# Conditioning products with the modulation weights stationary instead of the conditioning vectors

### What does this kernel compute?

```python
# layer 0: Wc is (1024, 3072); t, c are (8, 512)
cond = jnp.concatenate([t, c], axis=-1) @ Wc + bc
a1, g1, be1, a2, g2, be2 = jnp.split(cond[:, None, :], 6, axis=-1)
h = _layernorm(x, ln1_g, ln1_b) * (1.0 + g1) + be1
...
x = x + a1 * attn
h = _layernorm(x, ln2_g, ln2_b) * (1.0 + g2) + be2
...
x = x + a2 * h
# layer 1: ada_W is (512, 3072)
mod = jax.nn.silu(t_emb) @ ada_W + ada_b
shift_msa, scale_msa, gate_msa, shift_mlp, scale_mlp, gate_mlp = jnp.split(mod, 6, axis=-1)
```

### Which lines change?

The roles in the product are swapped: 128x128 blocks of the modulation weights are the stationary operand, the 8 conditioning columns the moving one. A vector takes 4 blocks of features times 8 (layer 0) or 4 (layer 1) blocks of the contraction, and the result stands in PSUM as 128 x 32, in the place and order where the transposes had put it. The copies to SBUF, their two row buffers, the transposes and two semaphores are gone; the bias additions wait for the products. The twelve vectors take 288 matmul instructions where they took 72.

```diff
@@ VectorE
-            def copy_mod(i):
+            def evacuate_mod(i):
+
 
                 dve.wait_ge(modw_done, i + 1)
-                for x in range(len(MOD_LOADS[i])):
-                    c = mod_vectors(i) + x
-                    since(dve, mod_t, c - 1)
-                    dve.tensor_copy(MOD_ROWS[c % 2], PS[0:B, mod_bank(i, x), :]).then_inc(mod_rows, 1)
-
-            def evacuate_mod(i):
-
-
                 for x, blk in enumerate(MOD_LOADS[i]):
-                    dve.wait_ge(mod_t, mod_vectors(i) + x + 1)
...
@@ TensorE
                 for x in range(vectors):
-                    for k in range(kn):
-                        mm = pe.matmul(PS[0:B, mod_bank(i, x), :], (CT if i < 6 else ST_)[:, k, :], w[:, k, x, :], start=k == 0, stop=k == kn - 1)
+                    for f in range(KC):
+                        for k in range(kn):
+                            mm = pe.matmul(PS[:, mod_bank(i, x), B * f:B * f + B], w[:, k, x, P * f:P * f + P], (CT if i < 6 else ST_)[:, k, :],
+                                           start=k == 0, stop=k == kn - 1)
                 mm.then_inc(modw_done, 1)
-
-            def transpose_mod(i):
-
-                for x in range(len(MOD_LOADS[i])):
-                    c = mod_vectors(i) + x
-                    pe.wait_ge(mod_rows, c + 1)
-                    for f in range(KC):
-                        mm = pe.transpose(PS[:, mod_bank(i, x), B * f:B * f + B], MOD_ROWS[c % 2][:, P * f:P * f + P], ID_F[0:B, 0:B])
-                    mm.then_inc(mod_t, 1)
```

More of the change, by code:

```diff
@@ L158, in build @@
         VEC_ROWS = F[0:104, 8704:8832]
-        MOD_ROWS = [F[0:B, 11264:11776], F[0:B, 11776:12288]]
         GATE_ROWS = sb("gate_rows", [KC * B, P])
@@ L196, in build @@
         modw_ld, modw_done = [sem("mod_weights_0"), sem("mod_weights_1")], sem("mod_products")
-        mod_rows, mod_t = sem("mod_rows_copied"), sem("mod_transposed")
         mod_evac, mod_steps = sem("mod_evacuated"), sem("scale_shift_steps")
@@ L582, in _ @@
             for i in range(2):
-                copy_mod(i)
                 evacuate_mod(i)
@@ L602, in a_body @@
                         split_square(PA, (u + 5) // 2)
-                    if last and u == 1:
-                        copy_mod(5)
                     if last and u == 2:
@@ L608, in a_body @@
                         evacuate_gate(1)
-                        copy_mod(6)
                     if last and u == 5:
@@ L622, in a_body @@
                         dve.tensor_tensor(A_VT[t % 2], PS[:, t, :], BV, ALU.add).then_inc(a_evac, 1)
-                    if last and t == 0:
-                        copy_mod(7)
                     if last and t == 1:
@@ L631, in a_body @@
                         dve.tensor_tensor(A_VL[:, t - 1], A_VT[(t - 1) % 2], A_VH[:, t - 1].bitcast(F32), ALU.subtract).then_inc(a_vlo, 1)
-                if first or last:
-                    copy_mod(2 if first else 8)
                 since(dve, a_exp, TT * n)
@@ L663, in a_body @@
                 if first:
-                    for i in (3, 4):
-                        copy_mod(i)
                     for i in (3, 4):
@@ L1098, in _ @@
                 mod_products(i)
-                transpose_mod(i)
             transpose_x(PA, 0)
@@ L1110, in a_body @@
                         mod_products(5)
-                    if last and u == 3:
-                        transpose_mod(5)
                     if last and u == 4:
@@ L1115, in a_body @@
                         mod_products(6)
-                    if last and u == 6:
-                        transpose_mod(6)
                     fc = u % KC
@@ L1135, in a_body @@
                         mod_products(7)
-                    if last and t == 2:
-                        transpose_mod(7)
                     if last and t == 3:
@@ L1165, in a_body @@
                     mm.then_inc(a_s, 1)
-                    if (first or last) and s == 0:
-                        transpose_mod(2 if first else 8)
                     if (first or last) and s == 1:
```

### Where does the old version spend its time?

One profiled execution on the slowest core, in us unless ns is written; L12 is line 12 of the kernel. 1 busy time (PEld: TensorE's weight loads), 2 busy tenths in 40 slices (PEclk: granted clock), 3 DMA queues, 4 the chain that ended last, 5 costly groups with the idle time before them and its releaser, 6 DMA issues.

```text
span 3307.8 us, 43126 instructions
## 1 busy us (share of the span) xinstructions
PE 3096.5 (94%) x14029; PEld 2355.0 (71%) x14029; DVE 1704.9 (52%) x3193; ACT 1323.9 (40%) x2341; POOL 1017.2 (31%) x775
## 2 busy tenths in 40 slices
PE   7999999999999999888888898989898899999998
PEld 4788876788888887665656565656565788888887
DVE  4344444422222224879796969797978532222221
ACT  1232322233233332647473848484747222222221
POOL 0010010011111111666575758585847000000000
PEclk9999999999999999999999999999999999999999
DMA  5312122311111111010101010101001411111100
GB/s 184 121 46 78 41 90 73 118 42 41 41 41 41 41 54 52 19 36 21 53 7 49 7 49 20 36 23 34 23 33 24 140 48 41 41 41 41 41 21 21
DMA packets 130508, 163.49 MB, mean 49 GB/s; under 512 B 40656, under 2 KB 57272, under 8 KB 130376
## 3 DMA queue, kind: packets, MB, share of 16 engines
q1 hardware_dynamic: 130376, 162.05, 14.9%
HBM read 127.88 MB, written 34.14 MB: 49 GB/s over the span
## 4 chain that ended last, share of the span: by engine, by line
PE 70%; DVE 19%; issue 5%; ACT 2%; DMA 2%; POOL 1%; SPq 1%; DVEq 0%; ACTq 0%; POOLq 0%
PE psum L1045 21%; PE psum L1047 20%; PE psum L1046 20%; DVE row_max_heads L756 7%; DVE pe_operands L745 3%; DVE work L771 2%; DVE pe_operands L798 2%; PE psum L1068 2%; PE psum L1094 2%; PE psum L1314 1%; PE psum L1296 1%; PE psum L1315 1%; DVE work L568 1%; DVE pe_operands L674 1%; POOL work L425 1%
## 5 line engine op out<-in xcount | busy, mean ns | idle before, releaser
L1045 PE MATMUL psum<-pe_operands 128*128 128x512 f32 x3200 | 1265.3, 395 | 37.1 <-DVE pe_operands L674 12.5
L1046 PE MATMUL psum<-pe_operands 128*128 128x512 f32 x3200 | 1251.8, 391 | 0.0
L1047 PE MATMUL psum<-pe_operands 128*128 128x512 f32 x3200 | 1251.6, 391 | 0.0
L453 POOL TENSOR_TENSOR pe_operands<-work,pe_operands 128x512 fp32r<-128x512 f32 x512 | 688.4, 1372 | 245.7 <-DVE pe_operands L798 128.2
L1045 PEld LDWEIGHTS psum<-pe_operands 128*128 128x128 f32 x3200 | 604.1, 189 | 186.8 <-DVE pe_operands L674 15.9
L674 DVE TENSOR_TENSOR pe_operands<-work,pe_operands 128x512 fp32r<-128x512 f32 x256 | 188.0, 734 | 1010.0 <-ACT pe_operands L944 1010.0
L1047 PEld LDWEIGHTS psum<-pe_operands 128*128 128x128 f32 x3200 | 603.7, 189 | 128.2
L1046 PEld LDWEIGHTS psum<-pe_operands 128*128 128x128 f32 x3200 | 605.0, 189 | 122.8
L425 POOL TENSOR_TENSOR work<-work 128x512 f32<-128x512 f32 x128 | 167.9, 1337 | 724.4 <-DVE work L701 403.2
L756 DVE TENSOR_REDUCE row_max_heads<-psum 128x1 f32<-128x512 f32 x512 | 336.9, 681 | 17.0 <-PE psum L1296 13.5
L1002 ACT ACTIVATE work<-psum 128x512 f32<-128x512 f32 x512 | 300.1, 617 | 36.1 <-PE psum L1306 35.4
(11 more groups left out here) (92 smaller groups left out, 2781.5 us busy)
## 6 DMA issues: line engine op xcount, KB each, us to landing
work<-in_x SPq DMA_DIRECT2D x16, 1024.0 KB, 6.4
work<-x_after_a SPq DMA_DIRECT2D x16, 1024.0 KB, 6.7
weight_stage<-in_W SPq DMA_DIRECT2D x64, 256.0 KB, 3.0
work<-x_after_b SPq DMA_DIRECT2D x16, 1024.0 KB, 5.6
work<-x_after_c SPq DMA_DIRECT2D x16, 1024.0 KB, 6.2
conditioning_weights<-in_Wc SPq DMA_DIRECT2D x6, 2048.0 KB, 11.5
work<-gates SPq DMA_DIRECT2D x32, 256.0 KB, 6.1
x_after_a<-work SPq DMA_DIRECT2D x8, 1024.0 KB, 4.4
```

Of the source, the lines that this page charges most:

```text
L453: pool.tensor_tensor(PTL[h % 2][:, t], PE[t], PTH[h % 2][:, t].bitcast(F32), ALU.subtract).then_inc(c_pl, 1)
L1045: pe.matmul(out, xh, wh, start=start, stop=False)
L1046: pe.matmul(out, xh, wl, start=False, stop=False)
L1047: return pe.matmul(out, xl, wh, start=False, stop=stop)
```

### How long did it take before?

| what | value |
|---|---|
| median time of three executions | 3312.1 us |
| these executions | 3307.32, 3312.1, 3315.72 us |
| span of the profiled execution | 3307.8 us |
| PE busy (matmuls) | 3096.5 us, 94% |
| PE weight loads busy | 2355.0 us, 71% |
| DVE busy | 1704.9 us, 52% |
| chain that ended last: PE / DVE / issue | 70% / 19% / 5% |
| PEclk in all 40 slices | 9 (90% or more) |

### What happened to the run time?

Change in run time: +1.5%.

The changed kernel takes 3359.6 us (median of four executions, 3353.66 to 3361.51) where the kernel before, run beside it, takes 3309.71 us: a ratio of 1.0149, 95% interval 1.0133 to 1.0166. It is slower by about 50 us.

What follows compares the result with a forecast made beforehand. The prediction took TensorE, busy 94% of the span, to bound the kernel. New products at 67 us against 72 us removed gave 3 to 5 us less: 3309 us, range 3293 to 3342.

Steps and rivals of the forecast that it cites:

- the sum for the new products: Conditioning products: 576 weight loads at 0.11 us a record, 63 us, plus about 4 us, making 67 us.
- the likeliest case: Whole kernel: 3309 us predicted, with chance 0.48 of a time within 0.3% of before.
- The strongest rival: TensorE at 1.2 GHz: first 128 records 27 us, not 14; later loads lose 2 to 8 each; 3340 us; no own chance.
- The chance of slower: Whole kernel: chance 0.35 of being slower by over 0.3%.
- old products, transposes and waits: Work removed from TensorE: products 62 us, slow first records 2.6, transposes 4, plus copy waits; together about 72 us.
- The step that nearly all of the gain lies at the start: Before the first sequence: nearly all of the 3 to 5 us gain; later loads 7.0 us against 6.9 and a transpose.
- The opposite rival: Conditioning products: a load takes 54 ns, about 0.065 us a record, giving 3283 us; no chance of its own stated.
- VectorE's copies: At the conditioning products: they matter only where TensorE waits for them, a few tenths to 0.8 us each.

### Why was the prediction wrong?

It forecast 3309 us, within 0.3% of before, with a range of 3293 to 3342. Measured were 3359.6 us, 1.5% slower and outside the range.

**The main cause.** TensorE's clock was at 1.2 GHz through most of the conditioning products (84 of 103.8 us, at the start by the pace of the records) and in 3 to 6 us of the large products behind each group of them. With nothing changed but 128 moving columns in place of 8, on the same 576 weight loads, the kernel takes 3303.48 us and not 3359.6: 56 us, more than the whole loss. The modulation weights come in nine loads of 2 MB, 0 to 8, each worked through in 64 records. In the changed kernel the clock in load 2 falls from 1.00 to 0.50 after some 4 us of products with 8 moving columns, and the weight loads that start in a microsecond fall from nine to five, while PE and its weight loads are busy all the time. All the conditioning products together, each group from its first record to the next other product, took 103.8 us with 8 moving columns and 65.9 us with 128. By the end of phase A those two kernels are 52.2 us apart, so 38 us lie in the conditioning products themselves, and most of the other 14 in the large products behind them, which ran at 0.43 us and not 0.23.

**The step that failed** is the sum for the new products, with the choice of the likeliest case in it: "576 weight loads ... I take 0.11 us a record: 63 us, plus about 4 us". Measured were 103.8 us for it, and large products slowed behind. The pace of a load at full clock was right. With 128 moving columns 64 records took 7.30 and 7.38 us, 0.114 to 0.115 us each, and from one start to the next the loads stand 0.110 to 0.114 us apart. But 0.11 us is a time at 2.4 GHz, and the sum took that clock for granted through 63 us of work of a kind that hardly occurs in the kernel before. Before, 8 columns moved only in transposes, groups of 4 or 8 records of 0.4 to 0.7 us, which are no evidence for a stretch of 7 or 14 us. The Trainium skill, "TensorE: Matmul & The Clock Gate", section "LDWEIGHTS (loading the stationary operand)", has a load take its columns divided by 1.2 GHz, by which an estimate for 128 columns is 107 ns. The traces come near it at full clock, with 0.110 to 0.115 us, and show 0.213 us at the low one.

**The strongest rival was the right mechanism.** It was the low clock at the start and behind it, with 27 us for the first 128 records: measured 27.45. Its total, 3340 us, was too low by some 20 us. It left 2 to 8 us for each of the seven later loads, and took the lower end: 13 us more at the start leave 18 of its 31 us over the forecast, 2.6 us a load. Measured were 37.4 us for the seven, 5.3 each. By when the sequences' results were stored, before and after, the loss is 9.0 us at the start (first large product at 51.55, not 42.55), 5.8 for load 2 (14.8 less 9.0), 10.5 for loads 3 and 4, 21.1 for loads 5 to 8, 46.4 us in all. A load of 64 records took 9.5 to 12 us where 7 had been expected, and six to thirteen large products behind it ran at 0.43 us and not 0.23, 1 to 3 us more. The chance of slower, 0.35, was too small, and the range's upper end with it.

**What the change was worth without the low clock.** The forecast set 67 us of new products against 72 us of old products, transposes and waits, "3 to 5 us less". That is borne out nearly: with 128 moving columns the kernel is faster than before by 6.5 us (ratio 0.998, 0.9971 to 0.9989). In the two traces it is 5.8 us ahead by the end of phase A and 9.9 us at the end; the 4.1 us between lie where the two kernels do the same, and no run shows where they come from. The step that nearly all of the gain lies at the start was not borne out: 2.3 us there (first large product at 40.25 and not 42.55), of which 0.7 were given back by sequence 0's store, and 3.2 us around loads 5 to 8, where the transposes of seven vectors and the waits for their copies are gone.

**The opposite rival** was that a load of 128 columns takes 54 ns, which the 136 ns records of the transposes' loads suggested, 82 ns of them taken as fixed (189 less 106 gives 83, and so 53 ns; nothing hangs on that). It was refused rightly, on the ground that the records of loads of only 8 columns already last 90 ns: the loads of 128 columns start 0.110 us apart or more.

**VectorE's copies** were off the path, as forecast: 8.8 us less work there, and the kernel was slower.

### What carries over to other kernels?

Count moving columns before swapping the operands of a thin product: with few of them the loads set the pace, and the low clock may then double it, also for the dense work behind. If the thin form is wanted, let the idle part of each load's time carry columns that nobody reads: 128 for 8 kept the loads' pace at 0.11 us here and gave back 56 us, while 32 gave back 5.6 us. What lies between 32 and 128 was not measured. And a sum of durations holds only at the clock at which they were measured, so ask of each new stretch what work keeps the clock up in it.

### What did the runs show of the hardware?

- The clock falls without any idle time. In load 2, some 4 us after the 512-column products stopped, PE and its weight loads are busy for 1.00 us of each microsecond and the granted clock goes from 1.00 to 0.50. The Trainium skill, "TensorE: Matmul & The Clock Gate", section "Why this matters for your kernels", advises against idle gaps between bursts to avoid such a fall; here it came with no gap, and that measurement decides for this kernel.
- The row of the granted clock can be wrong at the start: it reads 1.00 from 18 to 46 us in the changed kernel, where the loads start 0.213 us apart. That is the spacing in load 2 where the row reads 0.50; at 1.00 it is 0.112 there. So the low clock at the start is read from the pace of the records, and not from the row. The kernel before has this too: its first six conditioning records start 0.85 us apart, the later ones 0.43.
- Two stretches of the same 64 records with 32 moving columns came out at a mean clock of 0.54 and 0.85 in one execution, 13.14 and 8.29 us. Why these two differ was not settled.
